# Softmax sums turned and inverses spread on PE for half of the head pairs, instead of by DMA

**Profiler page.** One profiled execution on the slowest core, in us unless ns is written; L12 is line 12 of the kernel. 1 busy time (PEld: TensorE's weight loads), 2 busy tenths in 40 slices (PEclk: granted clock), 3 DMA queues, 4 the chain that ended last, 5 costly groups with the idle time before them and its releaser, 6 DMA issues.

```text
span 1166.6 us, 19883 instructions; the slowest of 8 cores (1135.0 to 1166.6 us)
## 1 busy us (share of the span) xinstructions
PE 1018.1 (87%) x5995; PEld 424.3 (36%) x6112; DVE 589.3 (51%) x744; ACT 517.1 (44%) x676; POOL 245.5 (21%) x282
## 2 busy tenths in 40 slices
PE   3697765886898989998999999999999999799998
PEld 1343322332343333333333333333333334344443
DVE  4455455465664565567655665578556311351211
ACT  2553433444454555345555554445555562133310
POOL 5441100002332331003122211004122120043320
PEclk9999988988898999999999999999999999899999
DMA  7977669955698996572533434563523345655553
GB/s 201 234 122 142 78 75 165 139 86 100 111 145 147 142 165 120 129 174 60 140 100 94 127 101 92 142 143 81 127 77 102 97 111 147 161 145 153 154 165 115
DMA packets 96089, 148.96 MB, mean 128 GB/s; under 512 B 34154, under 2 KB 38762, under 8 KB 94442
## 3 DMA queue, kind: packets, MB, share of 16 engines
q10 hardware_dynamic: 48640, 86.01, 27.9%
q0 software_dynamic: 3280, 23.86, 15.8%
q1 hardware_dynamic: 44068, 37.81, 15.7%
HBM read 157.52 MB, written 29.49 MB: 160 GB/s over the span
## 4 chain that ended last, share of the span: by engine, by line
PE 59%; DMA 18%; DVE 6%; issue 6%; SPq 4%; ACT 4%; POOL 2%; ACTq 1%; DVEq 0%; POOLq 0%
PE ps L866 36%; PE ps L858 9%; PE ps L842 6%; DMA rscr<-dinv 4%; DMA mrow<-mneg 4%; PE ps L825 4%; DMA dcol<-un 4%; DMA xt<-xr 3%; ACT Pt L1043 2%; DVE mpart L1138 2%; DMA rinv<-rscr 2%; DVE xn L1196 1%; SPq L584 1%; PE ps L800 1%; PE ps L812 1%
## 5 line engine op out<-in xcount | busy, mean ns | idle before, releaser
L1138 DVE TENSOR_REDUCE mpart<-ps 128x2 f32<-128x1024 f32 (+2 forms) x320 | 340.3, 1063 | 224.9 <-PE ps L825 138.8
L1043 ACT ACTIVATE Pt<-ps 128x1024 bf16<-128x1024 f32 (+1 forms) x320 | 286.3, 895 | 239.5 <-PE ps L812 123.8
L866 PE MATMUL ps<-xn,ring 128*128 128x512 bf16 x1501 | 360.3, 381 | 13.1 <-DVE actg L1217 10.1
L866 PEld LDWEIGHTS ps<-xn,ring 128*128 128x128 bf16 x1536 | 148.9, 98 | 190.8 <-issue 23.3
L720 POOL TENSOR_TENSOR h<-actg,upc 128x512 bf16<-128x512 f32 x96 | 121.8, 1269 | 373.0 <-ACT upc L1083 358.2
L866 PE MATMUL ps<-h,ring 128*128 128x512 bf16 x749 | 175.2, 379 | 0.9
L858 PE MATMUL ps<-Pt,VO 128*128 128x512 bf16 (+3 forms) x605 | 169.4, 358 | 6.3 <-issue 5.5
L825 PE MATMUL ps<-K,Q 33*128 33x512 bf16 (+3 forms) x640 | 114.3, 350 | 56.3 <-DVE mpart L1138 55.9
L842 PE MATMUL ps<-Q,K 33*128 33x512 bf16 (+3 forms) x640 | 115.5, 356 | 27.1 <-ACT Pt L1043 22.6
L1217 DVE SCALAR_TENSOR_TENSOR actg<-th,ps 128x512 f32<-128x512 f32 x96 | 65.9, 686 | 138.1 <-ACT th L1076 136.2
L866 PEld LDWEIGHTS ps<-h,ring 128*128 128x128 bf16 x768 | 74.5, 98 | 87.4 <-issue 1.4
(11 more groups left out here) (63 smaller groups left out, 558.1 us busy)
## 6 DMA issues: line engine op xcount, KB each, us to landing
ring<-wscr ACTq DMA_DIRECT2D x320, 256.0 KB, 3.9
xt<-xr SPq DMA_DIRECT2D x16, 512.0 KB, 8.8
rinv<-rscr SPq DMA_DIRECT2D x64, 128.0 KB, 5.8
resid<-xT SPq DMA_DIRECT2D x32, 256.0 KB, 6.6
out<-resid SPq DMA_DIRECT2D x32, 256.0 KB, 5.3
wscr<-wgT POOLq DMA_DIRECT2D x24, 256.0 KB, 6.9
wscr<-wuT POOLq DMA_DIRECT2D x24, 256.0 KB, 6.9
wscr<-wdT POOLq DMA_DIRECT2D x24, 256.0 KB, 8.2
```

Source lines behind the costliest of these rows:

```text
L866: mm = e.matmul(fb, ring[t % RING][:, k * 128:(k + 1) * 128], rhs[k], start=(first and k == 0), stop=(last and k == 7))
L1043: e.activation(Pt[n % 2].rearrange("p (a t) -> p a t", a=2)[:, :, off:512], S_PS.rearrange("p (a t) -> p a t", a=2)[:, :, off:512], AF.Exp ...
L1138: e.reduce_max(mpart[G % 2].rearrange("p (a x) -> p a x", a=2)[:, :, qt * 4 + rd:qt * 4 + rd + 1], A_PS.rearrange("p (a t) -> p a t", a=2) ...
```

**Old kernel.**

- timed executions: 1174.1 and 1297.14 us, median 1235.62
- profiled execution: 1168.17 us
- its span (core 2, the slowest): 1166.6 us
- mean granted clock of the eight cores: 0.966 to 0.977
- PE, VectorE (DVE), ScalarE (ACT) busy: 87%, 51%, 44%
- PE waits for a reduced maximum (L1138), whole span: 55.9 us, 45 times
- VectorE at L1189 waits for `rinv`: 19.6 us, 5 times
- PE waits ahead of the last output projection for `attn` (L1190): 6.8 us, once
- `mrow`, `rscr`, `dcol`, `rinv` transfers in the chain that ended last: 4%, 4%, 4%, 2% of the span

**Task.**

```python
y = layernorm(x)
q1, k1 = (y @ Wq1.T, y @ Wk1.T)          # (b, n, H, R1)
q2, k2 = (y @ Wq2.T, y @ Wk2.T)          # (b, n, H, R2)
v = y @ Wv.T                             # (b, n, H, 64)
A1 = jnp.einsum('bnhr,bmhr->bhnm', q1, k1)
A2 = jnp.einsum('bnhr,bmhr->bhnm', q2, k2)
logits = jnp.where(causal, -jnp.inf, A1 * A2 * SCALE)
attn = softmax(logits)
x = x + jnp.einsum('bhnm,bmhd->bnhd', attn, v).reshape(b, n, c) @ Wo.T + bo
z = layernorm(x)
gate, up = z @ (w_gate / 127).T, z @ (w_up / 127).T      # hidden 3072
x = x + (silu(gate) * up) @ (w_down / 127).T
```

**Patch.** The pairs of chunks 0 and 1 and pair 31 (`by_pe`) no longer use the DMAs. Eight fp32 products of one column each turn the two rows of sums to columns in A_PS; VectorE takes the reciprocal and splits it into two bf16 parts; sixteen bf16 products, with a part's column read 64 times over as the stationary operand and the identity as the moving one, spread the inverses over 64 partitions in A_PS; VectorE multiplies `un` by A_PS. These steps stand in the last slots' order beside the rounds of maxima, and DVE may now read a finished filling bank between two rounds of a slot. `slot_cost` counts 7 more at such a pair's end. The 14 empty units ("rest") in the filling go, and the values of chunk 3 are dealt differently around the first output projection. `un` has two buffers where chunk 0 had four. The weight conversions are waited for in groups of 5 where they were 4. The other 15 pairs keep the DMAs.

```diff
-MMS = {"val": 8, "wo": 8, "mean": 8, "sq": 8, "gate": 8, "up": 8, "down": 24, "rest": 14}
+MMS = {"val": 8, "wo": 8, "mean": 8, "sq": 8, "gate": 8, "up": 8, "down": 24}
...
-MAIN = (group("val", 2, range(5, 8)) + group("val", 3, range(5)) + group("wo", 0, range(8)) + norm2(0)
-        + group("val", 3, range(5, 8)) + [("rest", 0, 0)] + gate_up(0) + group("down", 0, range(6))
+MAIN = (group("val", 2, range(5, 8)) + group("val", 3, range(1)) + group("wo", 0, range(8))
+        + group("val", 3, range(1, 3)) + norm2(0) + group("val", 3, range(3, 8)) + gate_up(0) + group("down", 0, range(6))
...
+def by_pe(G):
+    return G < 16 or G == 8 * NCH - 1
...
+    if n in PAIR_END:
+        cost += 7.0
...
 def divide_slot(G):
-    s = slot_of_pair(G) + NK[G // 8] + (11 if G < 7 else 9 if G == 7 else 12)
+    s = slot_of_pair(G) + NK[G // 8] + (2 if by_pe(G) else 12)
...
+SPREAD_AT = {divide_slot(G): G for G in range(8 * NCH - 1) if by_pe(G)}
+COLUMNS_AT = {divide_slot(G) - 1: G for G in range(8 * NCH - 1) if by_pe(G)}
...
 def un_buf(G):
-    return G % 4 if G < 8 else G % 2
+    return G % 2
...
-CGRP = 4
+CGRP = 5
...
+            def turn_sums(G, na):
+                u = un[un_buf(G)]
+                e.wait_ge(un_ev, G + 1)
+                e.wait_ge(a_red, na)
+                for j in range(4):
+                    e.matmul(A_PS[:, j:j + 1], u[64:65, j * 128:(j + 1) * 128], cells[64:65, C_SUM:C_SUM + 1],
+                             start=True, stop=True)
+                for j in range(4):
+                    mm = e.matmul(A_PS[:, 512 + j:513 + j], u[32:64, 512 + j * 128:512 + (j + 1) * 128],
+                                  cells[32:64, C_SUM:C_SUM + 1], start=True, stop=True)
+                mm.then_inc(a_mm, 1)
+
+            def spread_inverses(G, na):
+                e.wait_ge(d_split, PE_PAIRS.index(G) + 1)
+                e.wait_ge(a_red, na)
+                for hh in range(2):
+                    for j in range(4):
+                        to = A_PS[64 * hh:64 * hh + 64, hh * 512 + j * 128:hh * 512 + (j + 1) * 128]
+                        for part in range(2):
+                            x = part * 8 + hh * 4 + j
+                            mm = e.matmul(to, parts[:, x:x + 1].to_broadcast([128, 64]), ident,
+                                          start=(part == 0), stop=(part == 1))
+                mm.then_inc(a_mm, 1)
...
+                if n in COLUMNS_AT:
+                    turn_sums(COLUMNS_AT[n], na)
+                    na += 1
+                if n in SPREAD_AT:
+                    spread_inverses(SPREAD_AT[n], na)
+                    na += 1
+                for _ in range(middle(n), POS[n + 1]):
                     next(fill)
...
+            def invert_columns(G, na):
+                k = PE_PAIRS.index(G)
+                e.wait_ge(a_mm, na + 1)
+                e.reciprocal(pinv.rearrange("p (a j) -> p a j", a=2),
+                             A_PS.rearrange("p (a t) -> p a t", a=2)[:, :, 0:4]).then_inc(a_red, 1)
+                e.wait_ge(a_red, na + 1)
+                e.tensor_copy(parts[:, 0:8], pinv).then_inc(d_high, 1)
+                e.wait_ge(d_high, k + 1)
+                e.tensor_sub(parts[:, 8:16], pinv, parts[:, 0:8]).then_inc(d_split, 1)
...
+            def divide_spread(G, na):
+                c, p = G // 8, G % 8
+                to = attn_of(c)[p]
+                e.wait_ge(a_mm, na + 1)
+                wait_attn(c)
+                u = un[un_buf(G)]
+                e.tensor_mul(to[0:64, :], u[0:64, 0:512], A_PS[0:64, 0:512])
+                e.tensor_mul(to[64:128, :], u[64:128, 512:1024], A_PS[64:128, 512:1024]).then_inc(a_red, 1)
```

More of the change, by code:

```diff
@@ L18 @@
 BF = ml_dtypes.bfloat16
-C_EPS, C_LNQ = 0, 1
+C_EPS, C_LNQ, C_SUM = 0, 1, 2
 def host_weights(Wq1, Wk1, Wq2, Wk2, Wv, Wo, bo, wg, wu, wd):
@@ L62, in host_weights @@
     cells[:, C_LNQ] = math.log(QSCL)
+    cells[63:65, C_SUM] = 1.0
     d["cells"] = cells
@@ L169, in slot_cost @@
         cost += 1.03 * round_width(G, k) / 512 + (0.35 if a_rounds(G)[k][1] == G // 8 else 0)
+    if n in PAIR_END:
+        cost += 7.0
     return cost
+PAIR_END = {slot_of_pair(G) + NK[G // 8] + 1 for G in range(8 * NCH - 1) if by_pe(G)}
 def positions(items, lo, hi):
@@ L209, with middle, read_end @@
     READ_AT[slot_end(_key, LATE.get(_key[0], 0))].append(_key)
+def middle(n):
+    return POS[n] + (POS[n + 1] - POS[n]) // 2
+def read_end(key):
+    return END[key] + LATE.get(key[0], 0)
 RSTD_AT = {slot_end(("sq", c, 0)) + 1: c for c in range(3)}
@@ L218 @@
 assert all(slot_end(("gate", c, 0), -7) >= slot_end(("sq", c, 0)) + 6 for c in range(3))
-INVERT = {slot_of_pair(G) + NK[G // 8] + 4: G for G in range(8 * NCH - 1)}
+INVERT = {slot_of_pair(G) + NK[G // 8] + 4: G for G in range(8 * NCH - 1) if not by_pe(G)}
 def divide_slot(G):
-    s = slot_of_pair(G) + NK[G // 8] + (11 if G < 7 else 9 if G == 7 else 12)
+    s = slot_of_pair(G) + NK[G // 8] + (2 if by_pe(G) else 12)
     if G // 8 == 1:
         s = max(s, slot_end(("wo", 0, 7)) + 1)
-    return s
-DIVIDE = {divide_slot(G): G for G in range(8 * NCH - 1)}
-assert len(DIVIDE) == 8 * NCH - 1
-assert all(slot_end(("wo", c, 0)) >= divide_slot(8 * c + 7) for c in range(3))
+    elif G // 8 == 3:
+        s = max(s, slot_end(("wo", 1, 7)) + 1)
+    return s
+DIVIDE = {divide_slot(G): G for G in range(8 * NCH - 1) if not by_pe(G)}
+SPREAD_AT = {divide_slot(G): G for G in range(8 * NCH - 1) if by_pe(G)}
+COLUMNS_AT = {divide_slot(G) - 1: G for G in range(8 * NCH - 1) if by_pe(G)}
+assert len(DIVIDE) + len(SPREAD_AT) == 8 * NCH - 1
+assert all(slot_end(("wo", c, 0), -7) >= divide_slot(8 * c + 7) + 1 for c in range(3))
+SPREAD_NO = {}
+_at = N_PRO
+for _n in range(NSLOT):
+    _at += len(ROUND_AT[_n]) + (_n in COLUMNS_AT)
+    if _n in SPREAD_AT:
+        _at += 1
+        SPREAD_NO[SPREAD_AT[_n]] = _at
+SPREAD_NO[8 * NCH - 1] = _at + 2
+N_A = _at + 2
+PE_PAIRS = [G for G in range(8 * NCH) if by_pe(G)]
+DMA_PAIRS = [G for G in range(8 * NCH) if not by_pe(G)]
+DMA_NO = {G: k for k, G in enumerate(DMA_PAIRS)}
 def un_buf(G):
-    return G % 4 if G < 8 else G % 2
+    return G % 2
 def un_before(G):
     return max((g for g in range(G) if un_buf(g) == un_buf(G)), default=None)
-assert all(divide_slot(un_before(G)) < slot_of_pair(G) + NK[G // 8] for G in range(4, 8 * NCH))
+assert all(divide_slot(un_before(G)) < slot_of_pair(G) + NK[G // 8] for G in range(2, 8 * NCH))
 SMALL_AT = {}
@@ L252 @@
         SMALL_AT.setdefault(MAX_SLOT[_G] + 3, []).append(("rows", _G))
-    if _G < 8 * NCH - 1:
+    if not by_pe(_G):
         SMALL_AT.setdefault(_e + 1, []).append(("sums", _G))
         SMALL_AT.setdefault(_e + 4, []).append(("out", _G))
-        SMALL_AT.setdefault(_e + (6 if _G == 7 else 7), []).append(("in", _G))
+        SMALL_AT.setdefault(_e + 7, []).append(("in", _G))
 assert all(MAX_SLOT[G] + 6 <= slot_of_pair(G) for G in range(3, 8 * NCH))
@@ L267 @@
 PRO_ROUNDS = [[]] * 8 + [[r] for r in range(4)] + [[4 + 2 * j, 5 + 2 * j] for j in range(4)]
-TURN = [6, 7, 2, 3, 0, 1, 4, 5]
+TURN = [6, 7, 0, 1, 2, 3, 4, 5]
 BANK_OF = {}
 _used = [0] * 8
-for _k, _key in enumerate(x for x in PRO + STAGE0 + MAIN if x[0] != "rest"):
+for _k, _key in enumerate(x for x in PRO + STAGE0 + MAIN):
     _b = 6 + _k % 2
@@ L380, in build @@
     act_g = [sb(f"actg_{i}", [128, 512], F32, L + 4096 + i * 2048) for i in range(2)]
-    un = [sb(f"un_{i}", [128, 1024], F32, (U + i * 4096 if i < 2 else L + (i - 2) * 8192)) for i in range(4)]
+    un = [sb(f"un_{i}", [128, 1024], F32, U + i * 4096) for i in range(2)]
     rsq = [sb(f"rsq_{k}", [128, 512], BF16, L + k * 1024) for k in range(8)]
@@ L422, in build @@
     dinv = [sb(f"dinv_{i}", [128, 8], F32, CO + 2944 + i * 32) for i in range(2)]
+    pinv = sb("pinv", [128, 8], F32, U + 10240)
+    parts = sb("parts", [128, 16], BF16, U + 10272)
     ident = sb("ident_sb", [128, 128], BF16, CO + 3008)
@@ L484, in build @@
     nrm = sem("nrm")
+    d_high = sem("d_high")
+    d_split = sem("d_split")
     tile_mm = sem("tile_mm")
@@ L511, in wait_tile, with wait_normed @@
         e.wait_ge(tile_mm, TILE_NO[kind, c, m, j] + 1)
+    def wait_normed(e, G):
+        if by_pe(G):
+            e.wait_ge(a_red, SPREAD_NO[G])
+        else:
+            e.wait_ge(nrm, DMA_NO[G] + 1)
     def attn_of(c):
@@ L561, in sums_to_columns @@
             def sums_to_columns(G):
-                b = G % 2
+                k = DMA_NO[G]
+                b = k % 2
                 u = un[un_buf(G)]
                 e.wait_ge(un_ev, G + 1)
-                if G >= 2:
-                    e.wait_ge(den_inv, G - 1)
+                if k >= 2:
+                    e.wait_ge(den_inv, k - 1)
                 e.dma_start(out=dcol[b][:, 0:4], in_=u[64:65, 0:512]).then_inc(ld_dcol[b], 16)
@@ L570, in inverses_out @@
             def inverses_out(G):
[L571 to L574, removed]
+                k = DMA_NO[G]
+                b = k % 2
+                e.wait_ge(den_inv, k + 1)
```

(93 more changed lines are left out.)

**Predicted.** In-order queues set the pace to chunk 1's end, the banks bounding chunk 0; later PE is 94% busy. Losses in chunk 0 and moved filling against gains in chunk 1, tail and clock sum near zero: 1168 us, range 1138 to 1200.

**After the run.** Run time went up by 3.2%.

The changed kernel takes 1205.1 us (median of 11 runs) against 1169.97 us of the kernel before (10 runs), a ratio of 1.0315 with a 95% interval of 1.0283 to 1.0347. The profiled execution has a span of 1201.4 us, 34.8 us more than before.

The account below looks back on a forecast made before the run.

Parts of the forecast that it names:

- That PE and VectorE stood for the DMAs of the sums up to the end of chunk 1: Up to chunk 1's end: PE waits 44.3 us for maxima; VectorE 31.7 us for columns of sums, 10.3 for spread inverses.
- 2.5 to 4.5 us of PE a pair: Per changed pair: 16 spreading products about 1.6 us, eight one-column fp32 products 1 to 3 us, together 2.5 to 4.5.
- Chunk 0 becomes 14 to 20 us longer, bound by the banks: Chunk 0: a pair goes from 12.5 us (10.5 without a stall) to 14 to 15.5; seven pairs take 14 to 20 more.
- The clock, with PE steadier, gives back 8 us: Granted clock of PE: with PE steadier it rises and gives back perhaps 8 us.
- Chunk 1 becomes 2 to 20 us shorter: Chunk 1: a pair goes from 24.7 us (20 without a stall) to 22 to 24.5, saving 2 to 20 us.
- The filling moved to later slots costs 6 us: Later slots: the filling products moved there add 6 us.
- The tail gives back 5 us: Tail: 5 us are given back; a 6.8 us wait ahead of the last output projection was left to gain.
- The strongest way to the slow side: Changed pairs: fp32 products alone cost 4 us each pair, PE stands through reciprocal and division; 1205 us; slower by over 2%: 0.26.

**Why the prediction was wrong.**

The forecast was 1168 us, between 1138 and 1200, no clear change. Measured were 1205.1 us against 1169.97, slower by 3.15%.

The main cause: in chunk 0 the new steps went into the place that was already full, the series of steps on the two accumulation banks that PE in its order cannot get past, and the clock of PE fell with it. Each pair of heads there has four slots with 5.5 rounds of maxima, and now also a turn, a reciprocal, a spread and a division. The stretch of seven pairs went from 87.8 to 121.3 us, which is 33.5 of the 34.8 us of the span. With chunk 0, the next two pairs and the order of the filling put back and seven pairs left on PE the kernel took 1171.4 us, where the kernel before took 1175.6 beside it. Turn and spread and the filling that was dealt anew around them were put back together; what part of the loss is the filling's was not separated.

Where the 33.5 us are: +23.7 us are PE's time for the turn and the spread, +15.7 us are the old products at a lower granted clock (0.67 against 0.86, their busy time from 57.2 to 72.9 us; about 15 us when products without a record are allowed for), and -5.8 us are less standing.

- *That PE and VectorE stood for the DMAs of the sums up to the end of chunk 1* was right as read, and so was that these stalls would go: no wait for a `dcol` or `rinv` transfer is left in either chunk. But removing them gave little. In chunk 0 PE's standing only fell from 30.6 to 24.8 us, because one long stall now and then (up to 7.8 us) was exchanged for three or four short waits with every pair (up to 1.5 us).
- *2.5 to 4.5 us of PE a pair* was right: 3.4 us in chunk 0 and 2.9 in chunk 1. With three quarters of these products left out in chunk 0, 17.8 us of PE, the stretch fell by 19.2 us: their time counts in full.
- *Chunk 0 becomes 14 to 20 us longer, bound by the banks.* The mechanism was right in the main, the size was not: 33.5 us. The sum itself is off: 14 to 15.5 us a pair against 12.5 are 10 to 21 us for seven. It also took 2 us of stall a pair away first, 14 us, and of these no more than 5.8 came. And it counted a microsecond in the series as one: VectorE holding the banks 1.4 us longer a pair, 9.6 us in all, made the stretch 17.1 us longer, 8.5 of them standing and 8.6 PE's products at a lower clock, so it cost 1.8. Eight rounds moved out of the chunk made it 14.0 us shorter. Forty more full products beside the banks made it only 2.3 us longer, while the clock rose from 0.67 to 0.78.
- *The clock, with PE steadier, gives back 8 us.* This step failed, with the wrong sign, and it is most of the gap in chunk 0. Chunk 0 became longer with nearly the same filling, and the clock fell from 0.86 to 0.67; that cost about 15 us. Value products took 418 ns in the mean before and 541 after. The clock is at 2.4 GHz or at 1.2 GHz, and five of its eight falls in chunk 0 came within 2 us of the start of a turn. The Trainium skill, "TensorE: Matmul & The Clock Gate", section "What's actually happening", says: "the default state is throttled, and activity releases the throttle." The trace agrees where PE stood 5.5 us without a product, in the kernel before (the clock fell to 0.50), and where full products were added (it rose to 0.78). PE being busy was not enough here: its busy share in chunk 0 rose from 65% to 80% while the clock fell.
- *Chunk 1 becomes 2 to 20 us shorter.* It became 5.8 us longer. The terms named (20 us, 2.5 to 4.5, 1.5, less 1) add up to 23 to 25 us a pair and not 22 to 24.5, which is 14 us less to 2 more. The 20 us of a pair without a stall left PE no standing at all: its busy time alone was 163.6 / 8 = 20.4 us a pair. What could be had was the standing, 33.7 us, of which 13.9 us went, against 19.8 us more busy time, and that with less filling than before (386 products dealt to the chunk's slots, where it was 431). With 14.7 of the 23.2 us of new products left out there, the chunk fell by 13.3 us, to 189.9: what they take is paid nearly in full, and it is more than the waits were worth.
- *The filling moved to later slots costs 6 us* was wrong (-1.1 us): PE was busy 18.6 us longer in the stretch from pair 15 to pair 31 and stood 19.7 us less (both somewhat less in truth, as 62 products before have no record). *The tail gives back 5 us* was near (-7.3 us). 3.9 us ahead of pair 0's copy were not in the sum.
- *The strongest way to the slow side* named 1205 us, the time that came, by another road: fp32 products at 4 us a pair and PE standing through the reciprocal. The turn took 1.9 us a pair in chunk 0; PE stood 3.5 us a pair, less than before; the clock made up the rest. That the number fits is chance.

What exactly lowers the clock in chunk 0 is open. Its falls stand near the turns, where a wait, one-column products and a slot without filling come together. Leaving three quarters of the small products out raised it only from 0.67 to 0.72, holding the banks longer lowered it to 0.60, and forty more full products raised it to 0.78; the wait, the small products and the missing filling were not separated further.

**What to carry to other kernels.**

When a transfer is replaced by products that need a buffer, count how long that buffer is held, and in which order, before counting what the engine has to do: here 1.4 us of holding cost 2.4 us, while 8.6 us of wide products beside it cost 2.3, as the clock rose with them. A stall that is rare but long can be cheaper than a short wait that comes with every pair; compare the totals of the standing before and after, not the longest waits. Take the time without a stall from the mean busy time of a stretch, and do not count on all of its standing. And do not book a higher clock because the engine will stand less: here its standing fell from 35% of the stretch to 20%, and the clock from 0.86 to 0.67.

**What the runs showed of the hardware.**

A narrow product is not cheap by its columns. Instructions that load weights or multiply for the turn and the spread in the kernel after (count, min/median/max in ns, first and last start):

```profile
L890 PEld LDWEIGHTS ps<-cells_sb,un x136: 181/187/333, 125.5 to 1026.7; 1*128 1x128 f32 x136
L893 PEld LDWEIGHTS ps<-cells_sb,un x136: 181/187/333, 125.9 to 1027.2; 32*128 32x128 f32 x136
```

```profile
L906 PEld LDWEIGHTS ps<-ident_sb,parts x272: 105/173/178, 130.4 to 1033.3; 128*64 128x64 bf16 x136
L906 PE MATMUL ps<-ident_sb,parts x272: 216/314/317, 130.4 to 1033.4; 128*64 128x128 bf16 x136
```

```profile
L945 PEld LDWEIGHTS ps<-attn,ring x192: 95/98/99, 261.1 to 1057.3; 128*128 128x128 bf16 x192
```

A load of 64 bf16 columns took 173 ns at the median where one of 128 columns took 98, and a load of 128 fp32 columns 187. The Trainium skill, "TensorE: Matmul & The Clock Gate", section "Weight-path perf modes — Fast Weight Load (FWL) and DoubleRow", gives the fast load to weights of 128 columns that are not fp32; the trace agrees in the order of the three. (The 64 columns are one column read 64 times over, so their number is not all that differs.) These times of single instructions overlap and are not what each costs: the sixteen spreading products of a pair took PE 0.89 us in the tail, at a clock of 1.00, and 1.45 us in chunk 0, at 0.67. Each fp32 product stands as two instructions in the trace (136 for the 68 products of either half), and one row or 32 rows made no difference. Eight fp32 products, for eight columns, took 1.5 us of PE in the tail, at a clock of 1.00, and 1.9 us in chunk 0, at 0.67.

The granted clock of chunk 0 fell as the stretch grew with the same or nearly the same filling: 0.86 at 87.8 us and 0.85 at 81.3 with the DMAs, 0.72 at 102.2 (with a quarter of the small products), 0.67 at 121.3, 0.60 at 138.4 us. Length alone does not set it: with forty more full products it was 0.78 at 123.7 us.
